# Layer 1 products as three split products each, and U plus identity folded into the output projection

## The chip, the cores and the metric

One Trainium2 chip, eight cores. Every core runs the same program on its own 16 of 128 graphs. The metric is device time in microseconds of the slowest core. Engines: PE is the Tensor engine (PEld its weight loads), DVE the Vector engine, ACT the Scalar engine, POOL the GpSimd engine, SP the queue that issues transfers. Each engine takes its instructions strictly in the order in which they stand in its program; a semaphore wait holds up everything behind it.

## The reference, cut to what matters

```python
_, U = eigh(normalised Laplacian of adj)                       # 120 x 120
agg = einsum('vn,bvd->bnd', U, h)                              # h = relu(layernorm(x))
out = relu(agg @ W1 + b1) @ W2 + b2                            # "xo", 120 x 512 per graph
g_x, phi_x = maxpool2(g_w @ out + g_b), maxpool2(ph_w @ out + ph_b)
theta_x = th_w @ out + th_b
p = softmax(theta_x^T phi_x)                                   # 512 x 256 per graph
w_y = batchnorm(wo_w @ (p g_x^T)^T + wo_b)
z = w_y + out
x = x + U z + z                                                # layer 1
# layer 2: h2 = relu(layernorm(x)); two 120 x 120 kernels from h2 W_lang, h2 W_grav; x + K (h2 W_V) W_O
```

All of it is float32.

## The kernel before, in words

Until about 570 us a core solves the eigenproblem; the first products of layer 1 (`y_all`) and the preparation of the weights stand between the solver's steps. Then a loop takes the 16 graphs in groups of four ("quads", `t`). In turn `t`, layer 1 of quad `t` runs beside layer 2 of quad `t-1` and the last pieces of quad `t-2`. So the first turn holds layer 1 alone, turns 1 to 3 hold both layers, and the last turns hold layer 2 and layer 1 of the last graph's second half.

A turn has 16 slots, four for a graph. Layer 1 of a graph is cut into eight stages (`s`), so that in the four slots of graph i the stages 0 to 3 of graph i stand beside the stages 4 to 7 of graph i-1:

- slot 0: stage 4 of graph i-1 (scores f = psi with xo, then the softmax), stage 0 of graph i (hidden layer);
- slot 1: stage 1 of graph i (`out`, which gives xo), stage 5 of graph i-1 (the probabilities are transposed);
- slot 2: stage 6 of graph i-1 (`gt` with the probabilities), stage 2 of graph i (phi and g, each followed by a pairwise maximum on DVE);
- slot 3: stage 7 of graph i-1 (multiplication by U plus identity, then the residual, the layernorm's statistics and its shift), stage 3 of graph i (`psi` from phi, `gt` from g).

On every engine a slot's layer 1 instructions come first and the layer 2 pieces given to the slot by a table behind them: products with W_lang, W_grav and W_V W_O on PE (`three`), copies on ACT, the diagonals, distances and mixing on DVE. PE fills the softmax's wait with these pieces; in the first turn it fills it with 16 products on idle data (`warm_products`).

Layer 2's large products already stand as three products of float32r pairs (high and low part). Layer 1's are plain float32 matmuls, each of which PE runs as two instructions. Where the layer 1 data leave PE, one instruction takes them from the bank: xo on DVE (L1586), psi and gt on ACT (L1503, L1505), the two halves of the transposed probabilities on DVE (L1608) and ACT (L1515). A semaphore in `L` goes with each: PE's scores wait for `a_psi`, the product of `gt` and the probabilities for `a_gt` and `a_ptc0`, `a_ptc1`, the projection by U (L1421) for `a_z`, which DVE raises once it has added the shift and xo to that product (L1611).

## Time and profile before

| | us |
|---|---|
| median of the runs (lowest to highest) | 940.04 (939.44 to 940.61) |
| the profiled execution | 938.93 |
| its span on the slowest core (core 1) | 937.1 |
| spans of the eight cores | 928.8 to 937.1 |
| busy on the slowest core: PE, DVE, ACT, POOL | 789.1, 703.1, 332.1, 208.0 |

The profiled execution lies 1.1 us below the median and 1.8 us above its own span. Busy time of the whole span mixes three regimes (the solver, the first turn, the turns with both layers), so that it is read by stretches. A busy PE here also counts matmuls whose ends are modelled; how long one really holds PE is read from the start of one to the start of the next.

### The profile page before, as it was taken

Reading aid. Unit: us, or ns where it says so; the run is one execution under the profiler, and the core shown is the slowest. Engines: PE = TensorE matmul, PEld = TensorE weight load, DVE = VectorE, ACT = ScalarE, POOL = GpSimd, SP = SyncE. Lnnn points to the kernel's source line nnn. Section 1 sums busy time; section 2 is a strip of 40 time slices with the busy share of each in tenths; the row PEclk is TensorE's granted clock in tenths of the full one; section 3 lists DMA queues with packets and bytes.
Section 4 is the critical chain, followed back from the end, with each engine's and each line's share of the span. In section 5 each row is a group of like instructions: output and inputs, shape, how many; then the busy total and the mean of one; then the engine's idle time right before and its main releaser. Section 6 shows DMA issues by size and latency. Waiting matters only on the chain. (4 is left out here: it accounts for less than half of the span.)

```text
span 937.1 us, 16202 instructions; the slowest of 8 cores (928.8 to 937.1 us)
## 1 busy us (share of the span) xinstructions
PE 789.1 (84%) x4080; PEld 564.9 (60%) x4080; DVE 703.1 (75%) x4869; ACT 332.1 (35%) x1028; POOL 208.0 (22%) x712
## 2 busy tenths in 40 slices
PE   0699999999999995656538757989999999999797
PEld 0576666666777774555423344547775776777485
DVE  1589999999999998989999995564367357536504
ACT  0244444444444442424421341333233223223321
POOL 0245555555444443111210020000000000000000
PEclk9779999999999997555558956999999999999999
DMA  9300000000000000102000002000002000200101
GB/s 171 88 2 2 1 2 2 2 2 2 2 1 3 1 2 2 45 1 90 1 1 0 1 0 85 0 1 1 1 1 84 2 1 1 85 1 1 43 1 42
DMA packets 11223, 18.10 MB, mean 19 GB/s; under 512 B 2441, under 2 KB 3075, under 8 KB 11131
## 3 DMA queue, kind: packets, MB, share of 16 engines
q1 hardware_dynamic: 11131, 17.07, 7.0%
q8 instruction: 33, 0.54, 0.2%
q14 instruction: 59, 0.48, 0.2%
HBM read 13.14 MB, written 3.93 MB: 18 GB/s over the span
## 5 line engine op out<-in xcount | busy, mean ns | idle before, releaser
L58 PE MATMUL hh_warm<-idle 128*128 128x256 bf16 x610 | 111.7, 285 | 21.2 <-DVE junk L308 21.2
L58 PEld LDWEIGHTS hh_warm<-idle 128*128 128x128 bf16 x610 | 52.1, 101 | 39.1 <-DVE junk L308 21.5
L641 DVE SCALAR_TENSOR_TENSOR pivot_table<-q_inv,fold_noff,pivot_table 120x12 f32<-120x12 f32 (+1 forms) x354 | 68.7, 236 | 0.0
L268 PE MATMUL hh_matrix<-u_row,vn_row 1*120 1x120 f32 x236 | 56.4, 319 | 7.9 <-DVE u_row L390 5.1
L287 ACT ACTIVATE y_scaled<-hh_y,off_and_ab_inv 120x119 f32<-120x119 f32 (+58 forms) x118 | 36.8, 312 | 73.9 <-DVE junk_y L370 73.9
L1343 POOL TENSOR_TENSOR rs<-ve,half_power 120x1 f32<-120x1 f32 x16 | 8.8, 548 | 239.2 <-DVE ve L1623 239.2
L636 DVE RECIPROCAL q_inv<-pivot_table 120x12 f32<-120x12 f32 (+1 forms) x354 | 59.6, 209 | 0.1
L268 PEld LDWEIGHTS hh_matrix<-u_row,vn_row 1*120 1x120 f32 x236 | 34.1, 182 | 38.7 <-DVE u_row L390 38.7
L252 PE MATMUL hh_y<-mat_a,hh_c_xcol 120*120 120x120 f32 x236 | 55.8, 319 | 1.2 <-POOL hh_c_xcol L223 1.2
L279 ACT ACTIVATE hh_c_norm<-hh_c_s,half_power 120x1 f32<-120x1 f32 x118 | 34.8, 295 | 61.4 <-DVE junk L336 61.4
L215 POOL TENSOR_TENSOR qt<-qt,q_add 120x120 f32<-120x120 f32 x118 | 52.9, 448 | 15.0 <-ACT q_add L297 8.2
L1068 PE MATMUL front_y<-w,front_ht 128*120 128x128 f32 x128 | 33.0, 439 | 18.1 <-ACT front_ht L1053 18.1
L252 PEld LDWEIGHTS hh_y<-mat_a,hh_c_xcol 120*120 120x120 f32 x236 | 34.6, 186 | 19.1 <-ACT mat_a L293 10.6
L264 PE MATMUL hh_matrix<-mat_a,ident 120*120 120x120 f32 x236 | 45.2, 274 | 0.0
L269 PE MATMUL hh_matrix<-vn_row,u_row 1*120 1x120 f32 x236 | 44.6, 269 | 0.0
L1068 PEld LDWEIGHTS front_y<-w,front_ht 128*120 128x120 f32 x128 | 28.0, 316 | 24.0 <-ACT front_ht L1053 24.0
L1510 ACT ACTIVATE prob<-bank,nmax 128x256 f32<-128x256 f32 x64 | 29.5, 473 | 36.6 <-DVE nmax L1597 36.6
L297 ACT ACTIVATE q_add<-hh_r,hh_c_vcn 120x120 f32<-120x120 f32 x118 | 42.0, 356 | 0.3
L293 ACT ACTIVATE mat_a<-hh_matrix 120x118 f32<-120x118 f32 (+58 forms) x118 | 26.0, 221 | 41.2 <-PE hh_matrix L269 41.2
L1541 ACT ACTIVATE z_t<-bank 128x480 f32<-128x480 f32 x32 | 18.1, 578 | 59.1 <-PE bank L1426 31.1
L1611 DVE SCALAR_TENSOR_TENSOR zt<-bank,bn,xo 120x512 f32<-120x512 f32 x16 | 12.0, 750 | 35.3 <-PE bank L1414 35.3
L1414 PE MATMUL bank<-prob_t,gt 128*120 128x512 f32 x64 | 32.4, 631 | 6.5 <-DVE prob_t L1608 6.5
(443 smaller groups left out, 2305.8 us busy)
## 6 DMA issues: line engine op xcount, KB each, us to landing
front_x<-in_x SPq DMA_DIRECT2D x1, 3840.0 KB, 24.2
x<-in_x SPq DMA_DIRECT2D x16, 240.0 KB, 4.2
out<-x SPq DMA_DIRECT2D x16, 240.0 KB, 2.7
raw<-in_L_gnn_W_lang SPq DMA_DIRECT2D x1, 1024.0 KB, 6.6
raw<-in_L_gnn_W_grav SPq DMA_DIRECT2D x1, 1024.0 KB, 5.5
raw<-in_L_gnn_W_O SPq DMA_DIRECT2D x1, 1024.0 KB, 7.8
raw<-in_L_gnn_W_V SPq DMA_DIRECT2D x1, 1024.0 KB, 10.1
w<-in_L_gnn_W SPq DMA_DIRECT2D x2, 256.0 KB, 24.7
```

The costliest lines, as they stand in the source:

```text
L58: nc.tensor.matmul(bank[:, 0:WARM_COLUMNS], idle[:, 0:P], idle[:, 0:WARM_COLUMNS], start=True, stop=True)
L215: G.tensor_tensor(qt[:, :], qt[:, :], q_add[:, :], ALU.subtract).then_inc(hh["qt"], 1)
L252: nc.tensor.matmul(ps_y[0:N, 0:N], c["xcol"][:, 0:1].to_broadcast([N, N]), mat[:, 0:N], start=True, stop=True).then_inc(hh["y"], 1)
L264: nc.tensor.matmul(ps_m[0:N, 0:N], ident[0:N, 0:N], mat[:, 0:N], start=True, stop=False)
L268: nc.tensor.matmul(ps_m[0:N, 0:N], vn_row[:, :], u_row[:, 0:N], start=False, stop=False)
L269: nc.tensor.matmul(ps_m[0:N, 0:N], u_row[:, :], vn_row[:, 0:N], start=False, stop=True).then_inc(hh["upd"], 1)
L279: A(c["norm"][:, :], c["s2"][:, :], ACT.Sqrt, bias=keep.half_power[0:N, 4:5]).then_inc(hh["norm"], 1)
L287: A(ys[:, rest], ps_y[0:N, rest], ACT.Copy, scale=pair_inv[:, 0:1]).then_inc(hh["ys"], 1)
L297: A(q_add[:, :], ps_r[0:N, 0:N], ACT.Copy, scale=c["vcn"][:, 0:1]).then_inc(hh["qm"], 1)
L636: V.reciprocal(qinv[g][:, 0:per], table[:, i - 1, part[g]]).then_inc(s_inv[g], 1)
L641: V.scalar_tensor_tensor(table[:, i, part[g]], qinv[g][:, 0:per], fold_e2[:, i - 1:i], table[:, i, part[g]], ALU.mult, ALU.add).then_inc(s ...
L1068: last = nc.tensor.matmul(front.yb[0:N, 0:HID], htf[:, c, :], w1[:, c, :], start=(c == 0), stop=(c == DC - 1))
```

## The change

Each layer 1 product on xo, psi, g and the probabilities is taken as three float32r products (`three`). For this each operand gets a high and a low part: ACT copies the value into the high part (rounded to float32r), and DVE subtracts the high part from the value for the low part. The semaphore on which PE waits (`a_xo`, `a_psi`, `a_gt`, `a_ptc0`, `a_ptc1`) is now raised by DVE's subtraction.

The multiplication by U plus identity is folded into what stands ahead of it: `wo_u` is wo turned by it, and `ut_x` is U plus identity with one more row for the batchnorm's shift, which meets the row of ones in xo. So stage 6 is three products of `ut_x` with xo and six of `gt` with the probabilities in one bank; PE's stage 7, DVE's `zt` and the buffer `zt` go. The two turned matrices are made by PE, ACT and DVE beside the first graph. DVE takes the layernorm's shift (`shift`) behind all layer 1 stages of a slot, no longer inside stage 7.

```diff
                     elif s == 2:
                         pe.wait_ge(L["xo"], n)
...
-                        nc.tensor.matmul(bC[:, :], ph_t[:, :], xo[:, :], start=True, stop=True).then_inc(L["ph"], 1)
+                        three(bC[:, :], [part[:, :] for part in ph_w], [part[:, :] for part in xo], True, True)\
+                            .then_inc(L["ph"], 1)
...
                     elif s == 4:
                         pe.wait_ge(L["psi"], n)
                         for c in range(LC):
                             bk = (bD, bE)[c // 2]
-                            last = nc.tensor.matmul(bk[:, (c % 2) * MP:(c % 2 + 1) * MP], xo[:, c * P:(c + 1) * P], psi[:, :],
-                                                    start=True, stop=True)
+                            last = three(bk[:, (c % 2) * MP:(c % 2 + 1) * MP], [part[:, c * P:(c + 1) * P] for part in xo],
+                                         [part[:, :] for part in psi], True, True)
...
                     elif s == 6:
+                        if first:
+                            pe.wait_ge(L["xo_full"], t * QUAD + (i + 2))
+                        three(bB[0:N, :], [part[:, :] for part in ut_x], [part[:, :] for part in xo], True, False)
+                        pe.wait_ge(L["gt"], n)
                         for mc in range(MC):
                             pe.wait_ge(L[f"ptc{mc}"], n)
-                            if mc == 0:
-                                pe.wait_ge(L["gt"], n)
-                                if first:
-                                    pe.wait_ge(L["xo"], t * QUAD + (i + 2))
-                            last = nc.tensor.matmul(bB[0:N, :], gt[:, mc, :], probt[:, mc, :],
-                                                    start=(mc == 0), stop=(mc == MC - 1))
-                        last.then_inc(L["wy"], 1)
-                    else:
-                        pe.wait_ge(L["z"], n)
-                        if first:
-                            pe.wait_ge(L["phi"], t * QUAD + (i + 2))
-                        nc.tensor.matmul(bC[0:N, :], keep.ut_i[:, :], zt[:, :], start=True, stop=True).then_inc(L["uz"], 1)
+                            last = three(bB[0:N, :], [part[:, mc, :] for part in gt], [part[:, mc, :] for part in probt],
+                                         False, mc == MC - 1)
+                        last.then_inc(L["uz"], 1)
...
                     elif s == 5:
-                        act.wait_ge(L["pt1"], n)
-                        A(probt[:, 1, :], bE[:, :], ACT.Copy).then_inc(L["ptc1"], 1)
+                        for mc in range(MC):
+                            act.wait_ge(L[f"pt{mc}"], n)
+                            A(probt[0][:, mc, :], (bD, bE)[mc][:, :], ACT.Copy).then_inc(L[f"pth{mc}"], 1)
...
                         dve.wait_ge(L["out"], n)
-                        V.tensor_tensor(xo[0:N, :], bB[0:N, :], b2[:, :], ALU.add).then_inc(L["xo"], 1)
+                        V.tensor_tensor(xo_full[:, :], bB[0:N, :], b2[:, :], ALU.add).then_inc(L["xo_full"], 1)
+                        dve.wait_ge(L["xo_hi"], n)
+                        V.tensor_tensor(xo[1][0:N, :], xo_full[:, :], xo[0][0:N, :], ALU.subtract).then_inc(L["xo"], 1)
...
+                    elif s == 3:
+                        dve.wait_ge(L["psi_hi"], n)
+                        V.tensor_tensor(psi[1][:, :], bA[0:N + 1, 0:MP], psi[0][:, :], ALU.subtract).then_inc(L["psi"], 1)
+                        dve.wait_ge(L["gt_hi"], n)
+                        V.tensor_tensor(gt[1][:, :, :], bC[:, 0:MC * N].rearrange("p (c n) -> p c n", c=MC), gt[0][:, :, :],
+                                        ALU.subtract).then_inc(L["gt"], 1)
...
                     elif s == 5:
-                        dve.wait_ge(L["pt0"], n)
-                        V.tensor_copy(probt[:, 0, :], bD[:, :]).then_inc(L["ptc0"], 1)
-                    elif s == 6:
-                        dve.wait_ge(L["wy"], n)
-                        V.scalar_tensor_tensor(zt[:, :], bB[0:N, :], bn[:, 6:7], xo[0:N, :], ALU.add, ALU.add)\
-                            .then_inc(L["z"], 1)
+                        for mc in range(MC):
+                            dve.wait_ge(L[f"pth{mc}"], n)
+                            V.tensor_tensor(probt[1][:, mc, :], (bD, bE)[mc][:, :], probt[0][:, mc, :], ALU.subtract)\
+                                .then_inc(L[f"ptc{mc}"], 1)
...
                         for i, s in stages(slot, first, second):
                             layer1(t, par, i, s)
+                        for i, s in stages(slot, first, second):
+                            if s == 7:
+                                shift(t, par, i)
```

How it moves instructions is seen best on DVE, in slots 10 and 11 of a turn with both layers, the first such turn whose graphs are in `x_1`. Here `gp` is the maximum that ends stage 2, `work_a<-gram_l` and `small` are layer 2's language diagonal, `x_1` to `ve` the residual and statistics of the graph before, `sh_1` its shift, `nmax` the first step of the softmax. Before:

```order
L1592 TENSOR_REDUCE gp<-bank 128x256 [waits a_g]
L1658 TENSOR_TENSOR work_a<-gram_l,ident 120x480 [waits b_free2]
L1659 TENSOR_REDUCE small<-work_a 120x4 [waits b_chain]
L1616 TENSOR_TENSOR x_1<-bank,x_1 120x512 [waits s_xin1_1,a_uz]
L1618 BN_STATS stats<-x_1 120x6 [waits a_x1]
L1620 MEMSET tick 120x1 [waits a_stats]
L1621 BN_AGGR mv<-stats 120x2
L1623 TENSOR_SCALAR ve<-mv 120x1 [waits a_aggr]
L1625 SCALAR_TENSOR_TENSOR sh_1<-mv,rs_1 120x1 [waits a_rstd]
L1652 TENSOR_SCALAR small<-small 120x4 [waits b_pow]
```

And in the changed kernel:

```order
L1620 TENSOR_REDUCE gp<-bank 128x256 [waits a_g]
L1696 TENSOR_TENSOR work_a<-gram_l,ident 120x480 [waits b_free2]
L1697 TENSOR_REDUCE small<-work_a 120x4 [waits b_chain]
L1648 TENSOR_TENSOR x_1<-bank,x_1 120x512 [waits s_xin1_1,a_uz]
L1650 BN_STATS stats<-x_1 120x6 [waits a_x1]
L1652 MEMSET tick 120x1 [waits a_stats]
L1653 BN_AGGR mv<-stats 120x2
L1655 TENSOR_SCALAR ve<-mv 120x1 [waits a_aggr]
L1624 TENSOR_TENSOR psi_lo<-bank,psi_hi 121x256 [waits a_psi_hi]
L1626 TENSOR_TENSOR gt_lo<-bank,gt_hi 128x240 [waits a_gt_hi]
L1663 SCALAR_TENSOR_TENSOR sh_1<-mv,rs_1 120x1 [waits a_rstd]
L1690 TENSOR_SCALAR small<-small 120x4 [waits b_pow]
```

Two subtractions have come in behind `ve`, and the first of them, `psi_lo`, is the one that lets PE's scores start.

On DVE again, slot 1 of the next turn, where the mixing of layer 2's kernels (`small`, `work_a`) also stands. `xo` is stage 1 of the coming graph, `prob_t` stage 5 of the one before, `ht_lo` the low part of layer 2's input. Before:

```order
L1586 TENSOR_TENSOR xo<-bank,b_all 120x512 [waits a_out,b_chain]
L1608 COPY prob_t<-bank 128x512 [waits a_pt0]
L1711 TENSOR_TENSOR ht_lo<-bank,ht_hi 128x4x120 [waits b_high]
L1652 TENSOR_SCALAR small<-small 120x4
L1653 RECIPROCAL small<-small 120x4 [waits b_chain]
```

And in the changed kernel:

```order
L1608 TENSOR_TENSOR xo_full<-bank,b_all 120x512 [waits a_out,b_chain]
L1610 TENSOR_TENSOR xo_lo<-xo_full,xo_hi 120x512 [waits a_xo_hi]
L1643 TENSOR_TENSOR prob_t_lo<-bank,prob_t_hi 128x512 [waits a_pth0]
L1643 TENSOR_TENSOR prob_t_lo<-bank,prob_t_hi 128x512 [waits a_pth1]
L1749 TENSOR_TENSOR ht_lo<-bank,ht_hi 128x4x120 [waits b_high]
L1690 TENSOR_SCALAR small<-small 120x4
L1691 RECIPROCAL small<-small 120x4 [waits b_chain]
```

Between xo and the probabilities DVE now waits for ACT's high part, and two subtractions stand where one copy stood.

On PE, stages 6, 2 and the start of 3, from the end of the transposes on, in the first turn. Before:

```order
L1414 MATMUL bank<-prob_t,gt 120x512 [waits a_xo,a_gt,a_ptc0]
L1414 MATMUL bank<-prob_t,gt 120x512 [waits a_ptc1]
L1376 MATMUL bank<-xo,ph_t 128x512 [waits a_xo]
L1379 MATMUL bank<-xo,g_t 128x512 [waits a_ptc0]
L1421 MATMUL bank<-zt,ut_i 120x512 [waits a_phi,a_z]
L1382 MATMUL bank<-phi,th 121x256 [waits a_phi]
```

And in the changed kernel:

```order
L1434 MATMUL bank<-xo_hi,ut_x_hi 120x512 [waits a_xo_full]
L1434 MATMUL bank<-xo_hi,ut_x_lo 120x512
L1434 MATMUL bank<-xo_lo,ut_x_hi 120x512
L1434 MATMUL bank<-prob_t_hi,gt_hi 120x512 [waits a_ptc0,a_gt]
L1434 MATMUL bank<-prob_t_hi,gt_lo 120x512
L1434 MATMUL bank<-prob_t_lo,gt_hi 120x512
L1434 MATMUL bank<-prob_t_hi,gt_hi 120x512 [waits a_ptc1]
L1434 MATMUL bank<-prob_t_hi,gt_lo 120x512
L1434 MATMUL bank<-prob_t_lo,gt_hi 120x512
L1434 MATMUL bank<-xo_hi,ph_w_hi 128x512 [waits a_gt,a_xo]
...
L1395 MATMUL bank<-phi,th 121x256 [waits a_phi]
```

The projection by U has gone from between g and psi; its work stands ahead of the probabilities' product, as one of three triples.

## Rows read from the trace of the kernel before

**Rows 1.** Busy time by stretch of the slowest core (columns named in the first row).

```profile
core 1: us, PE busy (x) PEld busy (x) DVE busy (x) ACT busy (x) POOL busy (x), PEclk, DMA share, GB/s
480.00:570.00 90.00, 56.67 (x163) 30.70 (x162) 85.74 (x650) 20.77 (x48) 6.16 (x21) 0.71 0.00 1
570.00:620.00 50.00, 44.76 (x181) 26.28 (x182) 27.03 (x63) 13.35 (x41) 1.64 (x3) 0.91 0.14 40
700.00:780.00 80.00, 78.24 (x365) 56.99 (x364) 43.85 (x115) 26.10 (x70) 2.66 (x4) 1.00 0.08 25
```

**Rows 2.** Chain that ended last, third turn: start, us on the chain, engine, line.

```profile
708.43 0.86 PE bank L1376 x2
...
710.56 0.86 PE bank L1421 x2
...
714.87 1.73 PE bank L1394 x8
...
717.68 2.78 PE bank L1426 x12
...
724.69 1.72 PE bank L1414 x4
```

**Rows 3.** Groups by line and form: ACT and DVE (busy us, mean ns).

```profile
L1711 DVE TENSOR_TENSOR ht_lo<-bank,ht_hi 128x480 fp32r<-128x480 f32 x16 | 10.1, 651 | 7.0 <-ACT ht_hi L1529 7.0
...
L1515 ACT ACTIVATE prob_t<-bank 128x512 f32<-128x512 f32 x16 | 9.6, 598 | 22.7 <-PE bank L1404 22.7
L1503 ACT ACTIVATE psi<-bank 121x256 f32<-121x256 f32 x16 | 6.2, 385 | 38.7 <-PE bank L1382 38.7
L1026 ACT ACTIVATE front_squares<-front_x 120x512 f32<-120x512 f32 x16 | 9.9, 618 | 0.8 <-PEq L203 0.8
```

**Rows 4.** Timeline of PE, first graph (start, us, idle before).

```profile
573.95 2.08 PE L1376 MATMUL bank<-xo,ph_t 121*128 121x512 f32 x2 [0.79 <-DVE xo L1586]
```

**Rows 5.** Timeline of PE, DVE and ACT, one period of the first turn.

```profile
597.78 1.09 PE L1404 MATMUL bank<-ident,prob 128*128 128x128 f32 x8 [1.03 <-DVE prob L1604]
...
604.78 0.69 DVE L1618 BATCH_NORM_STATS2 stats<-x 120x6 f32<-120x512 f32 x1
...
605.25 1.90 PE L1394 MATMUL bank<-psi,xo 121*128 121x256 f32 x8
...
605.73 0.15 DVE L1623 TENSOR_SCALAR ve<-mv 120x1 f32<-120x1 f32 x1
...
607.34 0.47 ACT L1510 ACTIVATE prob<-bank,nmax 128x256 f32<-128x256 f32 x1 [1.53 <-DVE nmax L1597]
...
610.79 1.09 PE L1404 MATMUL bank<-ident,prob 128*128 128x128 f32 x8 [1.04 <-DVE prob L1604]
```

**Rows 6.** Timeline of PE and DVE, slots 11 and 12 of the third turn.

```profile
756.99 1.24 PE L1394 MATMUL bank<-psi,xo 121*128 121x256 f32 x5
...
758.20 0.15 DVE L1623 TENSOR_SCALAR ve<-mv 120x1 f32<-120x1 f32 x1
```

**Rows 7.** Timeline of PE and DVE, where the second turn ends.

```profile
696.68 0.15 DVE L1623 TENSOR_SCALAR ve<-mv 120x1 f32<-120x1 f32 x1
...
696.75 1.89 PE L1394 MATMUL bank<-psi,xo 121*128 121x256 f32 x8
```

**Rows 8.** Timeline of PE and DVE, slot 1 of the third turn.

```profile
705.12 0.69 DVE L1586 TENSOR_TENSOR xo<-bank,b_all 120x512 f32<-120x512 f32 x1
...
706.46 1.98 PE L1414 MATMUL bank<-prob_t,gt 128*120 128x512 f32 x4 [1.76 <-DVE prob_t L1608]
...
707.56 1.10 DVE L1702 SCALAR_TENSOR_TENSOR work_a<-work_c,small,gram_l 120x120 f32<-120x120 f32 x4
```

**Rows 9.** Timeline of PE, the last graph's way through layer 1.

```profile
869.98 1.09 PE L1404 MATMUL bank<-ident,prob 128*128 128x128 f32 x8 [0.97 <-DVE prob L1604]
...
872.64 3.64 PE L1414 MATMUL bank<-prob_t,gt 128*120 128x512 f32 x4 [1.16 <-DVE prob_t L1608]
...
886.97 0.60 PE L1439 MATMUL bank<-ident,h 120*128 120x120 f32 x4 [1.48 <-ACT h L1548]
```

**Rows 10.** Busy time and granted clock in one microsecond after that wait.

```profile
873.00:874.00 1.00, 1.00 (x2) 0.44 (x2) 0.90 (x5) 0.00 (x0) 0.00 (x0) 0.50 0.00 0
```

90 lines of the change are left out of this document (61 added, 29 removed).

## The prediction, made before the changed kernel ran

> **What bounds the kernel now.** I read the busy times by stretch first [rows 1]. Until 570 us DVE is busy 85.74 of 90 us: the eigensolver is DVE's, and nothing that PE saves there counts. In the turns with both layers PE is busy 78.24 of 80 us, DVE 43.85 and ACT 26.10: there PE is the bound. In the first turn PE has 44.76 of 50 and the rest is waits. The chain of waits comes second [rows 2]: in the turns with both layers nearly every step is a PE step, and their lengths on the chain are PE's true prices. Third come the timelines at the places where the chain leaves PE: the softmax of the first turn [rows 5] and slot 1 of a turn [rows 8]. There DVE's order decides, and this change puts work on DVE and ACT and takes it from PE.
>
> **What PE saves.** A 512-column float32 product holds PE 0.86, the scores 1.73, the product with the probabilities 1.72, the projection by U 0.86 [rows 2]. A float32r matmul of 512 columns holds it 2.78 / 12 = 0.232 [rows 2], three of them 0.69. So phi and g save 2 x 0.17 = 0.34. Probabilities and projection took 1.72 + 0.86 = 2.58 and are now nine matmuls, 2.08: 0.50 saved. For the scores' 256 columns no float32r row exists. Between 0.116 (half of 0.232) and 0.232 (columns don't count), twelve cost 1.39 to 2.78; float32 halves with the columns (1.73 / 8 = 0.216 against 0.43 an instruction), so I take 1.4 and save 0.33. Together 1.17 per graph, if PE stays the bound; eleven graph periods would give 13 us.
>
> The Trainium skill (TensorE: Matmul & The Clock Gate, Back-to-back issue gap) prices a warm matmul at its columns over 2.4 GHz plus 2.5 ns, 216 ns for 512 columns, where [rows 2] give 232, so the measurement decides. By it the scores would take 12 x 0.109 = 1.31 (an estimate), and the sum would be some 0.8 lower.
>
> **What the low parts cost.** Every value now goes bank, ACT (high), DVE (low), PE. ACT's copies: 0.60 for 512 columns from a bank, 0.39 for 256, 0.62 from SBUF [rows 3]. DVE's subtraction is what ht_lo does for 480 columns, 0.65 [rows 3]; I take 0.67 for 512. For 256 columns, between half of that and all of it, I take 0.4, near ACT's 0.39. What matters is where a subtraction stands on DVE.
>
> *Scores.* psi_lo stands behind the residual, the statistics and `ve` of the graph before, where psi used to need ACT alone. So the scores can't start before `ve` ends plus 0.45.
>
> - Slot 11 to 12: the scores start at 756.99, `ve` ends at 758.35 [rows 6]; DVE gets there no earlier than before, because layer 2's diagonal, which waits for ACT's copy of a PE product, stands ahead of the residual. New start 758.8: 1.8 later. That PE would have been free 0.86 earlier, the projection gone, only makes the wait longer (2.7).
> - Last slot: `ve` ends at 696.83, scores at 696.75 [rows 7]: new start 697.3, 0.55 later, for the same reason.
> - Between slots 3 and 4, and 7 and 8, PE has enough layer 2 work ahead of the scores, and the residual is free earlier since its product no longer stands behind g: nothing lost.
>
> *Probabilities.* In slot 1 of a turn DVE does xo (705.12), the copy, and only then the mixing, whose last part ends at 708.66; PE starts the product at 706.46 after 1.76 idle [rows 8]. Now: xo_full until 705.8, ACT 0.62, xo_lo 0.67, first probability low part 0.67 (ACT's 0.60 lies beside xo_lo): 707.9, PE 1.4 later. Six matmuls take 1.39 where 1.72 stood, so the product ends 1.0 later. The second low part, 0.67 more, pushes the mixing by 2.1 to 710.9; behind it stand phi's and g's maxima (0.7 each), then PE's gt (0.43) and three layer 2 products like the projection's 0.86: scores at 715.4 instead of 714.87 - 0.16 = 714.71. That is 0.6 later; 0.2 is won ahead of it, since the shift no longer stands between statistics and softmax: +0.4. In slots 5, 9 and 13 the layer 2 work between transposes and product (2 us and more) covers the 2.7 us chain together with the 0.69 of the U part.
>
> **The sum, stage by stage, without the clock.**
>
> - Preparation: two ACT copies more, one PE transpose less, hidden under DVE's solver [rows 1]; 0, at worst 0.6.
> - First graph: phi starts at 573.95 after a wait for xo [rows 4]. xo_hi and xo_lo add 1.4, the turned matrices delay PE by some 0.3, psi_lo adds 0.4; phi and g, at the low clock as 2.08 for two instructions shows, give back 0.9. +1.2, between 0.5 and 2.5.
> - First turn, three periods: transposes to transposes is 13.01 now, 7.47 to the scores and 5.54 from there [rows 5]. New: xo_full to 0.6, xo_hi 1.25, xo_lo 1.95, low part 2.65; six matmuls to 4.05; phi and g to 5.4; then DVE: g's maximum to 6.3, residual 7.0, statistics to `ve` 1.1 (604.78 to 605.88 [rows 5]) 8.15, psi_lo 8.55: scores at 8.6, 1.1 later. From the scores: first maximum at 0.95, ACT's first exponential at 1.65, and 3.45 from there to the transposes (607.34 to 610.79 [rows 5]): 5.1. Period 13.7, +0.7, three times: +2.1.
> - Graph 3 through the first slots of the second turn: the same chain with two low parts of layer 2 ahead of xo, then PE-bound again. I take +1.1, between 0 and 2.
> - Rest of the second turn: slots 5 to 8: phi, g and the projection out of the way, -0.85; slots 8 to 12: scores, phi and g -0.67, product with the U part 2.08 for 1.72, +0.36, then the wait +1.8: +1.5; slots 12 to the end: -0.3 + 0.55: +0.25. In all +0.9.
> - Third and fourth turn: +0.4 (slots 0 to 4), -1.17 (slots 4 to 8), +1.5, +0.25: +1.0 each, +2.0.
> - Tail: from the last transposes (869.98) to the last transpose of layer 2's input (886.97) are 17.0 [rows 9]. The projection and its addition no longer stand behind the mixing, no xo of a coming graph stands ahead of the low parts, so residual, last layer 2 products and transpose come earlier: -2.2, between -3 and -0.5.
>
> Sum 1.2 + 2.1 + 1.1 + 0.9 + 2.0 - 2.2 = +5.1.
>
> **The clock.** At 872.64 the probabilities' product took 3.64 [rows 9] where the same four instructions took 1.98 at 706.46 [rows 8]: PE had waited 0.97 and 1.16 shortly before, and the granted clock behind them is 0.50, the lower level of 1.2 GHz [rows 10]. After the 1.76 of [rows 8] it stayed at 2.4. A fall costs 3.64 - 1.98 = 1.66. The change makes more such places: in each of three periods of the first turn PE does only psi's and gt's products between 5.4 and 8.6 (a fall there delays the second maximum, about 1.0); slot 1 of two turns, where it has only the U part between transposes and product (0.8, the rest hidden behind the mixing); slot 11 of three turns, idle 2.7 (1.6). All of them: 3.0 + 1.6 + 4.8 = 9.4; none: 0. Rows show one fall and one that didn't happen, so I take half, 4.7.
>
> **Forecast.** 5.1 + 4.7 = 9.8 above the profiled 938.93, which lies 1.1 below the median of the runs: 949.8. By itself it reaches from no fall (945.1) to nearly all.
>
> **The rivals.**
>
> - *PE stays the bound (faster).* If DVE comes to psi_lo before PE has used up its layer 2 work in slot 11 and in the last slot, and mixing hides in slot 1, the 13 us of PE's saving come through with the tail's 2.2, less the 3.3 of the first graph and first turn: 940.0 - 11.9 = 928. For it: DVE is busy only 43.85 of 80 us [rows 1]. Against: at 756.99 and 696.75 `ve` ends later than the scores start [rows 6, 7], and its queue waits for PE and ACT there, not for itself. It decides where `ve` ends more than 0.9 ahead of today's start. 0.17.
> - *The clock falls at every one of the places.* 5.1 + 9.4: 954.5. For it: PE does less there than ahead of 872.64. Against: DVE's chain, not PE, is the bound at five of them. The Trainium skill (TensorE: Matmul & The Clock Gate, HAM oscillation) says that a wait between bursts of matmuls, come back in each turn of a loop, throttles the clock anew each turn; by that rule it is this case, and the trace agrees at 872.64 alone. 0.18.
> - *The two sides cancel.* DVE's low parts run denser than I add them up, slot 11's wait is half and the clock holds: 941. For it: DVE's instructions overlap a little in the timeline. 0.08.
> - That the change doesn't do what it says would be float32r triples that hold PE longer than float32 (0.232 would have to be over 0.29): the chain excludes it for 512 columns; for the scores' 256 the upper bound, +1.05 a graph, lies inside the range.
>
> **How the numbers follow.** Forecast 0.57, faster rival 0.17, every fall 0.18, cancel 0.08. 0.2% is about 1.9 us, what a measurement of this kernel can tell from no change. Faster 0.17; same 0.07, from the cancelling case; slower 0.76. The range 938 to 957 leaves out the faster case and the far end of the falls; the forecast's own is 945 to 955.
>
> **What would show it.** In the trace after: scores that wait for psi's low part (a DVE releaser) in every slot 0 and 12, some 2.7 us in slot 11; the first turn's period 13.7; the probabilities' first triple 2.65 behind the transposes; slots 4 to 8 shorter by 1.2; a granted clock of 0.50 behind slot 11 in some turns; the last stretch 2 us shorter. I am wrong if PE's scores start without waiting for DVE, if a 256-column float32r matmul is far from 0.12, or if slot 11 costs PE nothing.

## The result and the profile after

The changed kernel takes 950.52 us (median of four runs, 950.21 to 952.13). The kernel before, on the same chip, takes 939.74 (936.82 to 940.61). The ratio is 1.0124, with a 95% interval from 1.0099 to 1.0149: the change costs 10.8 us. The forecast was 949.8. Ratios and intervals, here and below, are of the executions in which no die ran at a lower clock than the other; the medians are of all executions, and without the slow ones they differ by some 0.2 us at most.

The page of the profiled execution (950.21 us), first its span and its busy time:

```profile
span 948.4 us, 16557 instructions; the slowest of 8 cores (941.1 to 948.4 us)
...
PE 777.2 (82%) x4227; PEld 580.9 (61%) x4227; DVE 723.6 (76%) x4924; ACT 349.2 (37%) x1063; POOL 209.2 (22%) x712
```

PE is busy 777.2 us where it was busy 789.1: PE's work has become less, as was meant. DVE has 723.6 for 703.1 and ACT 349.2 for 332.1. PE's waits in the two layers, on the slowest core (columns: us in total, times, longest):

```profile
PE bank L1434 <- DVE psi_lo L1624: 11.1, 8, 2.4
PE bank L1434 <- DVE prob_t_lo L1643: 6.6, 7, 1.1
PE bank L1472 <- DVE work_c L1704: 3.2, 4, 1.5
...
PE bank L1370 <- DVE psi_lo L1624: 2.7, 2, 1.4
```

The first and the fourth row name psi's low part: 13.8 us of waiting in ten places, the longest 2.4. The second is the first low part of the probabilities; the wait for the copy in its place came to 6.5 before, so that little is new there. The third is layer 2's diagonal (`work_c`): its longest wait, 1.5, stands in the kernel before too, the other three (1.7 together) are new, and the prediction did not have them.

Slots 11 and 12 of the second turn, the place that answers to [rows 6] (start, us, engine, line; idle time and releaser in brackets):

```profile
677.06 0.39 ACT L1518 ACTIVATE psi_hi<-bank 121x256 fp32r<-121x256 f32 x1
...
677.85 0.38 PE L1434 MATMUL bank<-ht_lo,wg_t_hi 128*128 128x480 f32 x1
...
678.47 0.68 DVE L1648 TENSOR_TENSOR x<-bank,x 120x512 f32<-120x512 f32 x1
...
680.13 0.15 DVE L1655 TENSOR_SCALAR ve<-mv 120x1 f32<-120x1 f32 x1
680.20 0.41 DVE L1624 TENSOR_TENSOR psi_lo<-bank,psi_hi 121x256 fp32r<-121x256 f32 x1
...
680.67 0.39 PE L1434 MATMUL bank<-psi_hi,xo_hi 121*128 121x256 f32 x1 [2.44 <-DVE psi_lo L1624]
```

ACT has psi's high part at 677.45. PE has done its last product of layer 2 at 678.23. But DVE takes residual, statistics and `ve` first, and only then the subtraction, so that PE stands idle for 2.44 us. What the clock does behind that wait (PEclk is the third number from the end):

```profile
681.00:682.00 1.00, 1.00 (x11) 1.00 (x10) 0.93 (x4) 0.00 (x0) 0.00 (x0) 1.00 0.00 0
...
683.00:685.00 2.00, 2.00 (x6) 1.65 (x6) 0.49 (x3) 1.91 (x9) 0.00 (x0) 0.50 0.00 0
```

The scores themselves still run at 1.00. Two microseconds later the granted clock is 0.50, the lower level of 1.2 GHz. From the scores to the next transposes (692.18) are 11.51 us; before they were 10.17.

One period of the first turn, against [rows 5], on core 2, where the clock did not fall in this one:

```profile
593.90 1.09 PE L1417 MATMUL bank<-ident,prob 128*128 128x128 f32 x8
...
596.65 0.47 PE L1434 MATMUL bank<-prob_t_hi,gt_hi 128*120 128x512 f32 x1 [0.95 <-DVE prob_t_lo L1643]
...
602.04 0.41 DVE L1624 TENSOR_TENSOR psi_lo<-bank,psi_hi 121x256 fp32r<-121x256 f32 x1
...
602.75 0.36 PE L1434 MATMUL bank<-psi_hi,xo_hi 121*128 121x256 f32 x1
```

The first triple on the probabilities comes 2.75 behind the transposes and the scores come 8.85 behind them, where 7.47 stood. They begin as soon as `psi_lo` is there.

Slot 1 of the third turn, against [rows 8]:

```profile
713.57 0.69 DVE L1608 TENSOR_TENSOR xo_full<-bank,b_all 120x512 f32<-120x512 f32 x1
...
716.40 0.75 PE L1434 MATMUL bank<-prob_t_hi,gt_hi 128*120 128x512 f32 x1 [1.12 <-DVE prob_t_lo L1643]
...
724.37 0.69 PE L1434 MATMUL bank<-psi_hi,xo_hi 121*128 121x256 f32 x1
...
724.89 0.28 PE L1434 MATMUL bank<-psi_hi,xo_lo 121*128 121x256 f32 x1
...
725.01 0.28 PE L1434 MATMUL bank<-psi_lo,xo_hi 121*128 121x256 f32 x1
```

The product with the probabilities waits 1.12 here, after 0.97 for `xo_full`, and then runs at the low clock (0.43 from one matmul to the next). The last three rows are the scores of slot 4, and they hold a trap for whoever measures from mark to mark. The first of them stands right behind float32 matmuls of 512 columns and is recorded 0.52 ahead of the second, the second 0.12 ahead of the third. So the first row starts some 0.40 too early. (Behind float32 matmuls of 120 columns, as at the scores of the first turn, it is 0.1 to 0.15.) The stretches below that begin or end at the scores of slot 4 of the third and fourth turn are corrected by this 0.40, where the scores are float32r.

The last graph, against [rows 9]:

```profile
883.68 1.09 PE L1417 MATMUL bank<-ident,prob 128*128 128x128 f32 x8 [0.66 <-DVE prob L1638]
...
886.44 0.47 PE L1434 MATMUL bank<-prob_t_hi,gt_hi 128*120 128x512 f32 x1 [0.55 <-DVE prob_t_lo L1643]
...
898.54 0.60 PE L1447 MATMUL bank<-ident,h 120*128 120x120 f32 x4 [1.48 <-ACT h L1564]
```

From the last transposes to layer 2's last transpose are 14.86 us; before they were 17.0.

### The profile page after: what moved, and what is told of

It is laid out like the page before. It is cut to its first block and busy times, and to the rows that moved or that the text cites. A ratio compares the mean times of both kernels' runs of the same rounds, so it can differ in the third digit from the quotient of the medians.

```text
span 948.4 us, 16557 instructions; the slowest of 8 cores (941.1 to 948.4 us)
## 1 busy us (share of the span) xinstructions
PE 777.2 (82%) x4227; PEld 580.9 (61%) x4227; DVE 723.6 (76%) x4924; ACT 349.2 (37%) x1063; POOL 209.2 (22%) x712
## 5 line engine op out<-in xcount | busy, mean ns | idle before, releaser
L221 POOL TENSOR_TENSOR hh_c_alpha<-row_even,nudges 120x1 f32<-120x1 f32 x59 | 21.9, 371 | 64.0 <-DVE row_even L387 35.4
L1163 PE MATMUL w_t<-wo_full_t,raw 128*128 128x512 f32 x64 | 31.7, 641 | 4.8 <-ACT wvo_hi L1184 2.7
```

## The stretches, before and after

A core's solver ends at no fixed time: in the two profiles the first scores start between 572.9 and 581.3 (before) and between 573.5 and 579.5 (after), with no order among the cores. The kernel's time is that of the slowest core, so a good part of the spread of the runs probably comes from there. Sharper is a core's stretch from its first scores to the end of its span: 948.4 - 579.51 = 368.9 on core 4 after, 937.1 - 579.53 = 357.6 on core 1 before. The median over the eight cores is 367.9 after and 357.4 before. The experiments below are read by this stretch as well as by their times.

The parts of it, on core 4 after and core 1 before, from starts in the two timelines. "No fall" is the same stretch on a core, or in a turn, whose clock stayed up (for slots 12 to 0, where it never did, from the run with idle products below).

| stretch | forecast without the clock | measured, no fall | measured on core 4 |
|---|---|---|---|
| first product of layer 1 to first scores | +1.2 | | +0.1 |
| three periods of the first turn (13.01 each before) | +2.1 | +2.6 (13.95, 13.94, 13.72) | +3.8 (15.19, 13.95, 13.73) |
| from there to the second transposes of the second turn (13.90) | +1.1 | +1.2 | +2.7 |
| slots 0 to 4 (17.96) | +0.4 | -0.15 | +1.1 (second to third turn) |
| slots 4 to 8 (19.60) | -1.17 | -1.1 | -1.1 |
| slots 8 to 12 (22.69) | +1.5 | +1.4 | +1.4 |
| slots 12 to 0 (23.15) | +0.25 | +0.3 | +1.8 |
| last transposes to layer 2's last transpose (17.0) | -2.2 | -0.5 to -0.7 | -2.1 |

For the last row the end without a fall comes from the cores that agree: from the last transposes to the end of the span are 65.3 to 65.6 us on four cores before, whose clock stayed up, and 64.7 on three cores after; where it fell, 66.9 to 67.1 before and 66.3 to 66.5 after.

## The experiments

Ten kernels were run. "Stretch" is the median over the cores of the time from the first scores to the end of the span.

| | us | ratio to before (95%) | stretch |
|---|---|---|---|
| before | 939.1 to 939.7 | | 357.4 |
| changed kernel | 950.52 | 1.0124 (1.0099 to 1.0149) | 367.9 |
| low parts ahead of the residual | 947.88 | 1.0091 (1.0068 to 1.0113) | 366.5 |
| residual between maxima and reciprocal | 934.22 | 0.9945 (0.9929 to 0.9962) | 352.4 |
| idle products ahead of the scores | 944.71 | 1.0041 (1.0023 to 1.0059) | 363.5 |
| fold alone | 936.96 | 0.9974 (0.9953 to 0.9994) | 356.7 |
| fold alone, residual between | 936.80 | 0.9984 (0.9967 to 1.0000) | 356.7 |
| kernel before, residual between | 943.01 | 1.0047 (1.0029 to 1.0064) | 361.0 |
| changed kernel, scores in float32 | 934.43 | 0.9952 (0.9931 to 0.9973) | 353.1 |
| residual between, layer 2 pieces moved | 934.29 | 0.9939 (0.9918 to 0.9959) | 352.3 |
| float32 scores, V2 ahead of RG | 934.23 | 0.9950 (0.9932 to 0.9968) | 352.7 |
| the same with idle products in slot 1 | 934.29 | 0.9952 (0.9928 to 0.9976) | 352.7 |

The theory (theory 1 in the expectations): the loss is the place of the low parts in DVE's queue, psi's above all, and the clock that falls behind the wait for it. The main rival: it is the amount of work that DVE and ACT got, or products that hold PE longer.

### The low parts of psi and gt ahead of the residual

```diff
-AHEAD_FIRST, AHEAD_FIRST_ALONE = (1,), (0, 1)
+AHEAD_FIRST, AHEAD_FIRST_ALONE = (1, 3), (0, 1, 3)
```

> Edit: on DVE the low parts of psi and gt stand ahead of the residual and the layernorm's statistics of the graph before, in every fourth slot; nothing else moves, and the amount of work on each engine is that of the changed kernel. Theory 1 (DVE's queue order is what PE waits for, and the granted clock falls behind that wait): in the turns with both layers the wait of 2.44 us for psi_lo in slot 11 is gone, the scores of slot 12 start 2.4 earlier, their granted clock stays at 1.0, so that from those scores to the transposes is 9.8 to 10.2 instead of 11.5: 4.0 in each of three turns, 12 in all. In the first turn the scores come some 1.3 earlier, but the maxima then stand behind residual and statistics (1.8), so that the period stays within 0.5 of 13.7. Time 938.5, between 935 and 943. Rival (it is the amount of work that the change adds to DVE and ACT, or float32r triples that hold PE longer than float32 did): the time stays within 2 of the changed kernel's 950.5.

947.88: only 2.6 less than the changed kernel, well outside the range of theory 1. The waits that were named did go: slots 8 to 12 take 22.38 for 24.11 and from the scores of slot 12 to the transposes are 9.95 on every core, for 11.5. But the loss came back at the next place. The first turn of core 3:

```profile
609.28 0.36 PE L1434 MATMUL bank<-psi_hi,xo_hi 121*128 121x256 f32 x1
...
611.59 0.55 POOL L1348 TENSOR_TENSOR rs<-ve,half_power 120x1 f32<-120x1 f32 x1 [14.74 <-DVE ve L1655]
612.17 0.16 DVE L1663 SCALAR_TENSOR_TENSOR sh<-mv,rs 120x1 f32<-120x1 f32 x1 [0.66 <-POOL rs L1348]
612.25 1.28 DVE L1631 TENSOR_REDUCE nmax<-bank 128x2 f32<-128x512 f32 x2
...
616.41 0.77 PE L1417 MATMUL bank<-ident,prob 128*128 128x128 f32 x5 [2.83 <-DVE prob L1638]
```

The scores start at 609.28. DVE's maxima, the first step of the softmax behind them, start only at 612.25: residual, statistics, and then the shift, which waits for a power that POOL takes between 611.59 and 612.14, stand ahead of them. In the changed kernel the two low parts covered POOL's time. From scores to transposes it takes 7.1 for the 5.2 of the changed kernel, and PE waits 2.83 for the probabilities. So the period of the first turn is 14.6 to 15.7, not the 13.7 expected, and slots 4 to 8 take 0.8 more. In both orders the residual stands in front of something that PE or ACT wait for; moving it behind psi moves the loss to the maxima.

### Residual and statistics where DVE waits for the exponentials

```diff
                         for i, s in stages(slot, first, second):
+                            if s == 7 and t < QUADS:
+                                waiting.append((t, par, i))
+                                continue
                             layer1(t, par, i, s)
...
+                        for late in waiting:
+                            layer1(*late, 7)
                         dve.wait_ge(L["exp0"], n * 2)
```

> Edit: residual and statistics of a graph are put between the two maxima of the next graph's softmax and its reciprocal, where DVE waits for ACT's exponentials, and the shift behind the scaling of the probabilities; so the low parts of psi and gt stand right behind the pairwise maxima of phi and g. Theory 1 (DVE's order): as with the mere exchange of the two, slots 8 to 12 lose the wait of 2.44 and the fall of the clock behind it (12 in three turns); and since nothing stands ahead of the softmax's maxima, the first turn's scores start some 7.2 behind the transposes instead of 8.6 to 9.0, with 5.1 from the scores to the transposes: a period of 12.3 to 12.8 where it was 13.7 to 15.2, some 4 in all. Time 934, between 928 and 940. Rival 1 (amount of work): 950.5 within 2. Rival 2 (the residual comes so late that the next graph's xo, which needs the bank, or layer 2's input waits for it): the periods of the first turn stay at 13.7 or more and the time is 940 to 945.

934.22: faster than the changed kernel by 16.3 and than the kernel before by 0.55%, its interval clear of 1. The same place as above, on core 2:

```profile
605.32 0.36 PE L1434 MATMUL bank<-psi_hi,xo_hi 121*128 121x256 f32 x1
...
606.31 1.40 DVE L1631 TENSOR_REDUCE nmax<-bank 128x2 f32<-128x512 f32 x2 [0.63 <-PE bank L1434]
...
607.63 0.68 DVE L1650 TENSOR_TENSOR x<-bank,x 120x512 f32<-120x512 f32 x1
...
609.37 0.18 DVE L1637 RECIPROCAL rsum<-psum_row 128x4 f32<-128x4 f32 x1
```

The maxima start 1 us behind the scores, residual (607.63), statistics and `ve` fill the time in which ACT takes the exponentials, and the reciprocal follows at 609.37. No instruction has gone from any engine; it is the changed kernel with another order. So neither the amount of work nor the products' length makes the 10.8 us. The first turn's period is 13.0 to 13.2, not the 12.3 to 12.8 expected: scores 7.7 behind the transposes, where 7.2 was written.

### Idle products in PE's wait of slot 11

```diff
                     elif s == 4:
+                        if not begun and i == 2:
+                            warm_products(nc, keep.idle, bE, 20)
                         pe.wait_ge(L["psi"], n)
```

> Edit: 20 products of PE on idle data (0.11 us each, 2.2 in all, where PE waits 2.44 for psi_lo) ahead of the scores of slot 12 in the turns with both layers; their result is read by nobody. Theory 1 (part of the loss is the granted clock that falls behind the wait, 1.6 each of three times): the scores start within 0.3 of where they start now, the granted clock stays at 1.0 behind them, from the scores to the transposes is 9.9 instead of 11.5, and the time is 945.7, between 944 and 948. Rival (11.5 is due to work that piled up on PE's queue behind the wait, not to the clock): 11.5 stays and the time is 950.5 within 1.5, or 952 if the idle products are in the way.

944.71. The scores of slot 12 still wait for `psi_lo`, and the stretch from the scores of slot 8 is 24.11 as before. But the clock stays up:

```profile
680.00:683.00 3.00, 3.00 (x15) 2.61 (x14) 1.49 (x6) 2.65 (x10) 0.00 (x0) 1.00 0.03 5
```

From these scores to the transposes are 9.95 us on all eight cores in all three turns, where they were 11.44 to 11.51 on all eight cores in all three turns. So the fall costs 1.5, happened in every case of the changed kernel's profile, and is a part of the loss of its own: DVE is as late as ever, and 5.8 us are back (4.4 by the stretch). At other places the falls changed too, in both directions, in this one execution: in slot 1 of the third and fourth turn, where the changed kernel shows the longer stretch (12.5 for 11.2) in 3 of 16 cases, it now stands in 11 of 16 (12.4 to 12.6); behind the last transposes, where the clock fell on five cores of the changed kernel, it fell on none (64.7 to 64.8 to the end of the span).

### The fold alone

```diff
-                        three(bB[0:N, :], [part[:, :] for part in ut_x], [part[:, :] for part in xo], True, False)
+                        nc.tensor.matmul(bB[0:N, :], ut_x[:, :], xo[:, :], start=True, stop=False)
```

and so with each layer 1 product: float32, no high and low parts.

> Edit: one part of the change alone. U plus identity is folded into the output projection as in the changed kernel, but every layer 1 product stays plain float32 and has no low parts: DVE writes xo once, ACT writes psi and gt, DVE and ACT one half of the probabilities each, as in the kernel before. Theory 1 (the low parts on DVE are the loss, the fold alone is a gain): the product with U no longer stands behind DVE's addition of the shift; the first turn's period falls from 13.01 to some 12.3 (3 times 0.7), the wait of 1.76 ahead of the product with the probabilities shrinks to 0.9 in slot 1 of three turns, the last stretch is 2.2 shorter, the first graph 0.3 longer: 939.7 - 2.1 - 2.6 - 2.2 + 0.3 = 933, between 929 and 938. No wait for psi in slot 11 and no more falls of the clock than before. Rival (the fold is what costs: its product with xo stands ahead of the product with the probabilities, and the new order of the banks makes PE wait): 942 to 950, with PE waiting in slots 1 to 3.

936.96, inside the range, but 4 above what theory 1 wrote; by the stretch the fold wins 0.7, and that is the clock's: on the three cores of the kernel before whose clock stayed up to the end the stretch is 355.7 to 356.0, with the fold it is 356.5 to 357.0, and the fall behind the last transposes, which four cores had before, came on none. The terms came in part: slots 0 to 4 take 17.63 for 17.96, the first turn's periods 12.76 for 13.01 (12.3 was written), and the seam to the second turn takes 0.84 more. At that seam the clock now fell on all eight cores, against "no more falls" in the expectation (behind the transposes of core 3 the granted clock is 0.50 for two microseconds where it was 1.00 before, and the transposes take 1.97 for 1.09). What else was missing stands in the last slot of a turn, first the fold, then the kernel before:

```profile
780.60 1.04 PE L1463 MATMUL bank<-work_c,ones 120*120 120x480 f32 x2 [0.57 <-DVE work_c L1674]
```

```profile
776.22 1.02 PE L1421 MATMUL bank<-zt,ut_i 120*120 120x512 f32 x2
...
777.95 0.97 PE L1464 MATMUL bank<-work_c,ones 120*120 120x480 f32 x2
```

PE's product on `work_c` waits 0.57 for DVE. Before, the projection by U (0.86, at 776.22) stood ahead of it and covered that time. The fold took the projection out of slot 3, and slots 12 to 0 take 23.95 for 23.15, in every turn. A product that was saved where PE seemed the bound had been the cover of a wait.

### The same order with other arithmetic

```diff
                         for i, s in stages(slot, first, second):
+                            if s == 7 and t < QUADS:
+                                waiting.append((t, par, i))
+                                continue
                             layer1(t, par, i, s)
```

in the fold alone, and in the kernel before (where the shift first had to be taken out of stage 7).

> Edit: the fold alone, all products in plain float32 and no low parts, with residual and statistics between the softmax's maxima and its reciprocal. Theory 1 (putting the residual there pays above all where low parts stand on DVE: 16 for the changed kernel, little without them): the first turn's stretch from scores to transposes falls from 5.8 to 5.3, 0.5 in three periods and at the seam to the second turn; the wait of 0.6 for layer 2's diagonal in the last slot, which the projection covered before the fold, stays. 934.7, between 932 and 937, so that the splits with the same order (934.2) are worth nothing over it. Rival (the order is worth as much with any arithmetic, and the splits still cost 10 or more): 925 or less.

> Edit: the kernel before, neither split nor folded, with residual and statistics between the softmax's maxima and its reciprocal, and the shift behind the scaling. Theory 1 (PE is the bound in its turns with both layers, so an order of DVE moves nothing there): 0.25 less in three periods of the first turn and little else: 938.8, between 937 and 940.5. Rival (the new order is a gain of its own, whatever the arithmetic, and the 934.2 with split and fold owe everything to it): 934 or less.

With the fold alone the order is worth nothing (936.80 for 936.96, the same stretch); that is inside theory 1's range, but the 2 us that it had written did not come. With the same order the splits are worth 2.6 (934.22 for 936.80; 4.3 by the stretch), where theory 1 gave them nothing. In the kernel before the order costs 3.7 (943.01 for 939.33), which neither theory had. Where it does is seen in slot 1 of the fourth turn:

```profile
792.17 3.66 PE L1414 MATMUL bank<-prob_t,gt 128*120 128x512 f32 x4 [2.06 <-DVE prob_t L1610]
```

```profile
793.00:794.00 1.00, 1.00 (x3) 0.40 (x2) 0.96 (x4) 0.00 (x0) 0.00 (x0) 0.50 0.00 0
```

```profile
788.02 0.82 ACT L1548 ACTIVATE h<-x,sh,rs 120x512 f32<-120x512 f32 x1 [1.29 <-DVE sh L1633]
...
789.32 0.66 DVE L1720 TENSOR_TENSOR ht_lo<-bank,ht_hi 128x480 fp32r<-128x480 f32 x1 [0.77 <-ACT ht_hi L1529]
```

The edit makes DVE later in slot 1, and its other part is what shows there: with the shift (`sh`) behind the scaling, ACT's h waits 1.29 for it, ACT's next high part of layer 2 (`ht_hi`) stands behind h, and DVE waits 0.77 for that ahead of xo and the probabilities. PE waits 2.06 for the probabilities where it waited 1.76 in [rows 8], and behind it the clock is 0.50 and the product takes 3.66. From transposes to scores are 13.45 in 9 of 16 cases and 11.76 in the others; before it was 11.52 in 15 of 16. The seam to the second turn takes 0.9 more besides (14.76 for 13.90), and 16.2 to 16.4 on the five cores where the clock fell there. So the gain of 16 in the changed kernel is not the order's own. It is the removal of what stood ahead of `psi_lo`, as the next run confirms from the other side.

### The change without the scores' split

```diff
-A(psi[0][:, :], bA[0:N + 1, 0:MP], ACT.Copy).then_inc(L["psi_hi"], 1)
+A(psi[:, :], bA[0:N + 1, 0:MP], ACT.Copy).then_inc(L["psi"], 1)
...
-last = three(bk[:, (c % 2) * MP:(c % 2 + 1) * MP], [part[:, c * P:(c + 1) * P] for part in xo], ...)
+last = nc.tensor.matmul(bk[:, (c % 2) * MP:(c % 2 + 1) * MP], xo_fulls[i % 2][:, c * P:(c + 1) * P], psi[:, :], ...)
```

> Edit: the changed kernel, but the scores stay one plain float32 product: ACT writes psi and raises what PE waits for, psi has no low part; DVE's order is else that of the changed kernel, all other products are split. It costs PE 0.33 a graph. Theory 1 (of all low parts it is psi's, behind residual and statistics, that makes the loss): no wait in slot 11, slots 8 to 12 fall from 24.11 to 22.0, no fall of the clock behind them, slots 12 to 0 from 24.99 to 23.4; the first turn's scores come earlier, but its maxima stand behind the shift, which waits for the power on POOL, so that its period falls to 13.4 only. 938.5, between 935 and 942, within 4 of the kernel before. Rival (the loss moves on to the maxima, as where psi's low part was only put ahead): 945 to 948.

934.43, below the range. This is the clearest of the runs: but for psi's low part, which is gone, DVE's order is that of the changed kernel, PE has 0.33 more to do for each graph, and 16.1 us are back. Slots 11 and 12 of the second turn, on core 1:

```profile
671.14 0.39 ACT L1518 ACTIVATE psi<-bank 121x256 f32<-121x256 f32 x1
...
671.93 0.38 PE L1434 MATMUL bank<-ht_lo,wg_t_hi 128*128 128x480 f32 x1
...
672.16 1.89 PE L1407 MATMUL bank<-psi,xo_full 121*128 121x256 f32 x8
672.56 0.68 DVE L1648 TENSOR_TENSOR x<-bank,x 120x512 f32<-120x512 f32 x1
```

ACT alone delivers psi (671.14), the scores follow layer 2's product without a gap, and the residual starts while they run. Slots 8 to 12 take 21.83: 0.86 less than before, where 0.84 are saved by phi, g, the probabilities and the projection. From the scores of slot 12 to the transposes are 10.13, no fall there in any turn. The first turn's periods are 13.05 to 13.08 where 13.4 was written. So the split of the scores, with psi's low part, costs the whole of the loss, and the other splits with the fold are worth 4 to 5 us.

### Where the rest of PE's saving goes

With float32 scores PE saves 0.84 a graph, 3.4 a turn, and a turn is only 1.2 to 1.4 shorter (82.0 for 83.4, third turn). Slots 4 to 8 and 8 to 12 give it all (18.75 for 19.59, 21.83 for 22.69), slots 12 to 0 nothing (23.12) and slots 0 to 4 take 0.4 more (18.33). Three runs went for these two places.

```diff
-FILL = [4.0, 1.4, 1.4, 1.0]
+FILL = [3.6, 1.9, 1.2, 1.1]
...
-order = order[:split] + order[split + 2:] + order[split:split + 2]
+order = order[:split] + order[split + 2:-1] + [order[split], order[-1], order[split + 1]]
```

> Edit: the changed kernel with residual and statistics between maxima and reciprocal, and in the table of layer 2 pieces one product of four parts moved from slot 12 to slot 11, one from slot 8 to slots 5 to 7, and one part of V2 ahead of the product RG in slot 15. Theory 1 (what is left of PE's saving is eaten where a wait for DVE is longer than the layer 2 work that covers it: 0.7 for psi_lo in slot 11, 0.6 to 0.8 for the diagonal in slot 15): both waits go in three turns, slots 8 to 12 fall from 22.4 to 21.7, slots 12 to 0 from 22.9 to 22.2: 930, between 928 and 932.5. Rival (DVE as a whole is the bound of a turn by now, and the waits come back elsewhere): 934 within 1.5.

934.29, as the rival had it, but by another way than its own. Both waits went, and a turn whose clock stays up takes 80.6 for 81.9, as theory 1 wanted. But in slot 1 the clock now fell in 11 of 16 cases (12.9 to 14.2 from transposes to scores, else 11.7), with the residual between maxima and reciprocal alone in 2 of 16. And behind the last transposes, where it had fallen on one core of eight, it now fell on all (67.0 to 67.2 to the end of the span for 65.6 to 65.8). What the turn wins, the clock takes back in this execution.

The second line of that diff alone, with float32 scores:

> Edit: the changed kernel with plain float32 scores (no low part of psi), and one of the last two parts of layer 2's V2 put ahead of the product RG in each turn's last slots. Theory 1 (the fold took the projection away from ahead of RG, so that PE waits 0.6 there for the diagonal on DVE, and that alone holds slots 12 to 0 at 23.1): the wait goes, 12 to 0 falls to 22.4 in three turns, 2.1 in all, and from the first scores to the end it takes 351.0 where the float32 scores alone took 353.1; 932.4, between 930.5 and 934. Rival (the diagonal or what follows it on DVE is the bound, and PE waits elsewhere as long): 353 and 934.4 within 1.

934.23: the rival. From transposes to scores in slots 13 to 0 it takes 12.28 for 12.98, as theory 1 had it, and from there to the next transposes 7.2 for 6.5. PE comes 0.7 earlier to the same work:

```profile
777.66 0.65 DVE L1709 SCALAR_TENSOR_TENSOR gram_g<-gram_g,bank 120x480 f32<-120x480 f32 x1
...
778.36 1.04 PE L1447 MATMUL bank<-ident,h 120*128 120x120 f32 x8 [0.17 <-DVE gram_g L1709]
779.11 1.28 DVE L1631 TENSOR_REDUCE nmax<-bank 128x2 f32<-128x512 f32 x2
```

PE's transposes wait for layer 2's distances on DVE (`gram_g`, a bank), and the softmax's maxima stand behind that and four more pieces, at 779.11, 3 us behind the start of the scores (776.08), where 1 us would do: in this order DVE is the bound across this seam, and PE's 0.7 there is worth nothing.

```diff
                     elif s == 6:
                         if first:
+                            if i < 0:
+                                warm_products(nc, keep.idle, bA, 9)
                             pe.wait_ge(L["xo_full"], t * QUAD + (i + 2))
                         three(bB[0:N, :], [part[:, :] for part in ut_x], [part[:, :] for part in xo], True, False)
+                        if first and i < 0:
+                            warm_products(nc, keep.idle, bA, 8)
```

> Edit: as the run with V2 ahead of RG and float32 scores, with 9 products on idle data ahead of the product with ut_x and 8 behind it in each turn's first stage 6, where PE waits 1.2 for xo and 1.1 for the first low part of the probabilities; nobody reads their result. Theory 1 (the granted clock falls behind these waits in some turns, which costs 1.1 each): no core has a slot 1 in which the stretch from transposes to scores takes 13.0, all take 11.8, and from the first scores to the end every core takes 349.5 to 351; 931.3, between 929 and 933. Rival (the idle products are in the way of the true ones, or the falls don't depend on the wait): stretches of 12.2 or more in all turns, or falls as often as without, 933 to 936.

934.29. Half of theory 1 came: from transposes to scores in slot 1 of the third and fourth turn it takes 11.83 on all cores, no fall in 16 cases. The other half is the rival's: at the seam to the second turn the idle products stand in the way (9.5 to 9.85 for 8.15).

```profile
626.67 1.58 PE L58 MATMUL bank<-idle 128*128 128x256 bf16 x9
...
628.00 0.47 PE L1438 MATMUL bank<-xo_hi,ut_x_hi 121*120 121x512 f32 x1
...
628.78 1.05 PE L58 MATMUL bank<-idle 128*128 128x256 bf16 x8
```

The bank was free when `xo_full` ended (625.78), but PE did its transposes and nine idle products until 628. The two sides cancel, and in part by luck: behind the last transposes, where this run has no idle products, the clock fell on four cores of the run without them and on none here (66.1 to 66.3 to the end of the span for 64.3 to 64.6).

Five kernels thus end at 934.2 to 934.4 and beat both the kernel before and the changed one. I can't tell them apart by their times; by the median stretch they lie within 0.8 of each other.

## Why the prediction was right, and where it was not

The mechanism was right, and the runs showed it: PE is the bound in the turns with both layers only as long as DVE's queue is not, and psi's low part behind `ve` is where it becomes that (float32 scores: 16.1 us back). The prices of the places held: slots 8 to 12 +1.4 (forecast +1.5), slots 4 to 8 -1.1 (-1.17, and so the whole of PE's saving), 2.44 of waiting in slot 11 (2.7), the first triple behind the transposes at 2.75 (2.65), a float32r matmul of 256 columns at 0.12 (0.116 to 0.12), 1.5 for a fall behind slot 11 (1.6). The forecast's 9.8 above the profiled execution stands against 11.3. Inside that sum steps failed, and they cancelled in part: on core 4 the clock's falls come to some 7 where 4.7 was written, and all the rest to some 4.3 where 5.1 was. That 9.8 lies so near 11.3 is in part luck.

- *First graph, +1.2.* It was +0.1 between these two cores; from the solver's last copy to the first scores the medians over the eight are 10.65 and 10.96, +0.3. The parts by which PE waits came as written (1.4 for xo's parts), but on core 4 phi and g gave back 1.7 and not the 0.9 that I took at the low clock. There the clock was up by then:

```profile
571.00:572.00 1.00, 1.00 (x4) 0.47 (x3) 0.87 (x6) 0.43 (x2) 0.00 (x0) 0.50 0.84 283
...
574.00:576.00 2.00, 0.82 (x4) 0.69 (x5) 0.89 (x2) 0.40 (x1) 0.00 (x0) 1.00 0.93 272
576.00:578.00 2.00, 2.00 (x6) 0.94 (x4) 1.38 (x2) 0.00 (x0) 0.00 (x0) 0.56 0.99 264
```

  The two turned matrices and the hidden layer's product keep PE busy from 569.8 to 573; the grant rises as they end, stands at 1.00 through a wait of 2.17 and is down again from 576 to 578. So it is on four of the eight cores. On the other four the clock stayed at 0.50, and phi and g took 2.73 where 3.58 stood, which is the 0.9 as written. The price of an operation at 1.2 GHz was carried to a place where the clock is not the same on all cores.

- *The clock, half of 9.4.* 4.7 was too little: the new falls on core 4 cost some 8.5 (the difference of the two measured columns of the table, with slots 12 to 0 taken three times), less the 1.5 of the fall that the kernel before has at its end, so that some 7 are left. Its parts came otherwise as well. Slot 11 was no matter of half: all three falls on all eight cores, 24 of 24. The first turn's were fewer (one of three periods on seven cores, 1.3 on core 4, none on core 1), slot 1's rarer (3 of 16). Two were not in the list: at the second scores of the second turn, on three cores, from scores to transposes 6.9 for 5.4, and behind the last transposes, on five cores.
- *Tail, -2.2.* Measured -2.1, but that is luck, for the reason was another. Most of it is the fall of [rows 9], which happened on core 1 before and not on core 4 after: there the product with the probabilities and what precedes it take some 4.3 from the transposes, before 6.3. Compared at the same clock the end is only 0.5 to 0.7 shorter. The 17.0 that I started from held a fall, and the prediction named that fall two parts further down without taking it out here.
- *Slots 0 to 4, +0.4.* They were 0.15 shorter where the clock held. Not settled by a run of its own; in the trace the two waits of slot 1 are 0.97 and 1.12, in sum 0.3 more than the one before, so that the rest of that stretch must have given back more than I wrote.
- *Third and fourth turn, +1.0 each.* +0.4 each without the clock, from the step above.
- *A term missed.* The fold uncovers layer 2's diagonal in the last slot (0.57 of waiting, 0.8 in the stretch, with the fold alone). In the changed kernel it stands inside the +0.3 of slots 12 to 0, which I had from other terms.

The Trainium skill (TensorE: Matmul & The Clock Gate, HAM oscillation) has it that a wait between bursts, come back in each turn of a loop, throttles the clock anew each turn. The prediction saw that rule borne out at one place only and gave it 0.18. For slot 11 the traces now agree with it without exception (24 of 24); for slot 1 they agree in some turns and not in others (3 of 16 in the changed kernel, none to 11 of 16 in the kernels of the experiments, one profiled execution each), and why one turn falls and the next not stays open.

Of the rivals, the one in which the clock falls at every place (954.5) was right for slot 11 and wrong for most of the first turn and of slot 1. The one in which the sides cancel (941) fell with the ratio's interval. The one in which PE stays the bound (928) fell with the wait of 2.44. It was right that PE's saving is worth something where DVE is in time, but not on how much: of the 12 us that it forecast, float32 scores and the other order bring 5 to 6 (934). The three runs that went for more of it (idle products in slot 1, layer 2's pieces at other places) brought none; what would is not shown.

## What to carry to other kernels

When a product is split into high and low parts, ask of each operand what stands ahead of its subtraction in that engine's queue. Here the parts of phi, g and the probabilities pay for themselves, and the one of psi, behind residual and statistics, cost 16 us until it was left whole or the residual put into a wait that DVE has anyway. Before a product is taken out of a busy engine's queue, look at which wait it covers, and read a stretch's time with its granted clock beside it, since a wait of the matrix engine is paid twice where the clock falls behind it.

## What the runs showed of the hardware that I had not expected

- Where the clock stays up, a stretch repeats to 0.02 us on all cores and in all turns (slots 8 to 12: 22.68 to 22.69 before, 24.11 to 24.12 after); the spread of the whole kernel's time is probably for the most part the solver's end (8 us between cores of one execution before, 6 after) and the falls of the clock.
- The clock holds or falls behind the same wait: with 1.2 and 1.1 of waiting in slot 1 the stretch from transposes to scores took 11.84 or 13.0 in the same execution (float32 scores). Nor did the falls of one place follow those of another: with the falls in slot 12 gone, slot 1 fell in 11 of 16 cases with the idle products and with the pieces moved, and in 2 of 16 in two other kernels (residual between maxima and reciprocal, scores in float32), in one execution each.
- A float32r matmul is recorded some 0.40 ahead of the time at which its columns can run where it follows float32 ones of 512 columns, and 0.1 to 0.15 ahead where it follows float32 ones of 120 columns.
